# Adaptive-norm attention with a mixture of experts on eight cores: new orders of work, norms on ScalarE, rotary sums from PSUM, no mixing on GpSimd

### Which function is being tuned?

```python
sa, ca, ga, sb, cb, gb = (silu(c) @ wmod) in six parts      # ga, gb kept at least 0.25 from 0
h = layernorm(x) * (1 + ca) + sa
q = h @ Wq                         # 16 heads of 64
k, v = split(h @ Wkv)              # one key and one value head for all 16 heads
q, k = rope(q), rope(k)            # t * cos + rotate_half(t) * sin
attn = softmax(q @ k.T / 8, causal)
x = x + ga * (attn @ v) @ Wo
h = layernorm(x) * (1 + cb) + sb
probs = softmax(h @ gate_w.T)      # 8 experts, the two largest are kept
x = x + gb * sum over experts of comb[e] * (h @ expert_w[e].T + expert_b[e])
```

### Which lines change?

The arithmetic asked of each stage stays the same; engines, places and orders change.

- **Norms.** All three norms of rows are done by ScalarE, as x times the reciprocal root plus a shift. VectorE works out the shift (minus mean times reciprocal root) in a short instruction `shift/s`. Before, VectorE did own rows and key group 0, GpSimd group 1.
- **Rotation on VectorE.** The sine product goes to SBUF first, then the cosine product is written back in place into the PSUM buffer, and the sum reads one operand from PSUM and one from SBUF. The buffer of a query half is free only after the sum (`wait_rotated`). Group 1's keys and tile 1's queries stay with GpSimd.
- **No mixing on GpSimd.** `MIX_BY_POOL` is empty; VectorE mixes tile 0 too, and ScalarE's copy of the experts' results goes.
- **Splits.** Three pairs are unsplit, not one; six are split by GpSimd, not four.
- **First block.** Its scores come in two jobs of two quads, not one of four.
- **Loads.** The second half of the query weights and the small tables go from ScalarE's queue to SyncE's, behind the first keys' rotary table; the queries' rotary table goes to ScalarE's.
- **Fillers and orders.** There are 34 filler matmuls, not 17, eleven of them behind tile 0's experts; all five lists are new.

```diff
-UNSPLIT = {(1, 0)}
-SPLIT_BY_POOL = {(3, 0), (4, 4), (6, 6), (7, 3)}
+UNSPLIT = {(0, 0), (1, 0), (2, 0)}
+SPLIT_BY_POOL = {(1, 1), (3, 3), (4, 0), (5, 0), (7, 1), (7, 3)}
...
-MIX_BY_POOL = {0}
+MIX_BY_POOL = set()
...
     "dve": """
-        stats/2 silu normed/2 mod/0 stats/0 qrope/0/0 qadd/0/0 normed/0 qrope/0/1 stats/1 qadd/0/1 krope/0 kadd/0
...
+        stats/2 silu shift/2 mod/0 stats/0 shift/0 qrope/0/0 stats/1 qrope/0/1 shift/1 qadd/0/0 qadd/0/1 krope/0
...
-    ("sp", "xo"), ("act", "first"), ("sp", "x0"), ("act", "wq0"), ("sp", "rope_q"), ("sp", "rope_k0"), ("act",
-    "wq1"), ("act", "small"), ("sp", "x1"), ("sp", "rope_k1"), ("sp", "mod1"), ("sp", "wo"), ("sp", "we"),
-    ("sp", "eb")]
+    ("sp", "xo"), ("act", "first"), ("sp", "x0"), ("act", "wq0"), ("sp", "rope_k0"), ("act", "rope_q"), ("sp",
+    "wq1"), ("sp", "small"), ("sp", "x1"), ("sp", "rope_k1"), ("sp", "mod1"), ("sp", "wo"), ("sp", "we"), ("sp",
+    "eb")]
...
     n = min(QUADS, 2 * in_bank if width <= BANK else 1)
+    if j == SEQUENCE[0]:
+        n = min(n, QUADS // 2)
+        in_bank = min(in_bank, n)
...
+        def wait_rotated(engine, u, h):
+            if (u, h) in QUERIES_BY_POOL:
+                engine.wait_ge(q_sum[u][h], 1)
+            else:
+                wait_taken(engine, ("q", u, h))
...
-                    for i in range(SLOTS):
-                        last = nc.scalar.activation(normed[:, s, i, :], x_sb[:, s * SLOTS + i, :], ACT.Identity,
+                    for i in range(TILES if s == OWN_ROWS else SLOTS):
+                        from_ = x_own[:, i, :] if s == OWN_ROWS else x_sb[:, s * SLOTS + i, :]
+                        last = nc.scalar.activation(normed[:, s, i, :], from_, ACT.Identity,
                                                     bias=shift[:, s, i:i + 1], scale=rstd[:, s, i:i + 1])
...
-                    nc.vector.tensor_tensor(halved(k_cos[:, g]), halved(parts),
-                                            rope_k[:, in_blocks(g), 0:1, :].to_broadcast([T, SLOTS, 2, HALF]), ALU.mult)
-                    nc.vector.tensor_tensor(halved(k_sin[:, g]), halves_exchanged(parts),
-                                            rope_k[:, in_blocks(g), 1:3, :], ALU.mult)\
+                    link(nc.vector.tensor_tensor(halved(k_sin[:, g]), halves_exchanged(parts), rope_k[:, in_blocks(g), 1:3, :], ALU.mult))
+                    nc.vector.tensor_tensor(halved(parts), halved(parts),
+                                            rope_k[:, in_blocks(g), 0:1, :].to_broadcast([T, SLOTS, 2, HALF]), ALU.mult)\
                         .then_inc(keys_read[g], 1)
...
-                    nc.vector.tensor_tensor(halved(q_cos[:, h]), halved(parts), q_table(u, 0), ALU.mult)
-                    nc.vector.tensor_tensor(halved(q_sin[:, h]), halves_exchanged(parts), q_table(u, 1), ALU.mult).then_inc(free_of(("q", u, h)), 1)
+                    link(nc.vector.tensor_tensor(halved(q_sin[:, h]), halves_exchanged(parts), q_table(u, 1), ALU.mult))
+                    nc.vector.tensor_tensor(halved(parts), halved(parts), q_table(u, 0), ALU.mult).then_inc(q_read[u][h], 1)
```

More of the change, by code:

```diff
@@ new lines @@
+        warm/0/10@3 mod/0@2 warm/1/3@3 xT/2@2 warm/2/2@3 q/0/0@1 warm/3/1@3 q/1/1@3 q/0/1@0 xT/0@2 q/1/0@3
+        warm/4/2@2 kv/0@3 qT/0/0@2 qT/0/1@0 warm/5/2@1 kT/0@1 warm/6/2@2 xT/1@2 qT/1/0@3 scores/0/0@1 kv/1@2
+        scores/0/1@0 scores/1/0@1 scores/2/0@0 mod/1@3 qT/1/1@2 warm/7/1@3 turn/0/0@3 scores/2/1@1 scores/3/0@0
+        turn/1/0@3 pv/0/0 scores/3/1@1 kT/1@3 turn/1/1@2 pv/1/0 gates@2 scores/4/0@0 scores/4/1@1 pv/1/1 turn/2/0@3
+        turn/2/1@2 scores/4/2@0 scores/4/3@1 turn/2/2@3 pv/2/0 scores/5/0@0 turn/3/0@2 pv/2/1 turn/3/1@1 turn/3/2@3
@@ new lines @@
+        router/0@0 turn/7/1@2 pv/6/4 pv/6/5 turn/7/2@1 pv/6/6 turn/7/3@2 pv/7/0 turn/7/4@0 turn/7/5@3 pv/7/1
+        turn/7/6@2 pv/7/2 combT/0@1 turn/7/7@0 pv/7/3 pv/7/4 pv/7/5 pv/7/6 pv/7/7 bias/0@2 expert/0@1 wo/1@3
+        warm/8/7@2 norm2T/1@0 warm/9/2@3 router/1@0 expert/1@1 warm/10/1@3 combT/1@2 warm/11/1@3 bias/1@3""",
+    "act": """
+        silu normed/2 hT/2 normed/0 qraw/1/1 mask hT/0 qraw/1/0 normed/1 qhigh/0/0 vhigh/0 khigh/0 qhigh/0/1 hT/1
+        qhigh/1/0 exp/0/0 kvraw/1 exp/0/1 vhigh/1 exp/1/0 exp/2/0 split/0/0 qhigh/1/1 exp/2/1 split/1/0 exp/3/0
+        khigh/1 split/1/1 exp/3/1 o/0 gates exp/4/0 exp/4/1 split/2/0 split/2/1 o/1 exp/4/2 split/2/2 exp/4/3
+        split/3/0 exp/5/0 split/3/1 split/3/2 o/2 exp/5/1 split/3/3 exp/5/2 split/4/0 exp/5/3 split/4/1 o/3 exp/6/0
+        split/4/2 split/4/3 exp/6/1 split/4/4 exp/6/2 exp/6/3 split/5/0 split/5/1 split/5/2 exp/7/0 split/5/3
+        exp/7/1 o/4 split/5/4 exp/7/2 split/5/5 exp/7/3 split/6/0 split/6/1 o/5 split/6/2 split/6/3 split/6/4 h2T/0
+        split/6/5 split/6/6 split/7/0 split/7/1 split/7/2 o/6 top/0 split/7/3 split/7/4 split/7/5 split/7/6 combT/0
+        split/7/7 o/7 h2T/1 top/1 combT/1""",
@@ L89 @@
     "pool": """
[L90 to L93 removed]
+        rstd/2 rstd/0 rstd/1 qrope/1/0 qrope/1/1 krope/1 norm/0/0 norm/0/1 norm/1/0 norm/2/0 norm/2/1 psplit/1/1
```

79 lines of the change are left out of this document (28 added, 51 removed).

### What does the profiler show before the change?

The page is one execution under the profiler, slowest core; times in us unless marked ns, Lnnn a source line. Parts: engine busy times, 40 slices in busy tenths (PEclk is TensorE's granted clock), DMA queues, the critical chain, the costliest instruction groups (busy, mean ns, idle before and its releaser), DMA issues.

```text
span 109.0 us, 1588 instructions; the slowest of 8 cores (106.9 to 109.0 us)
## 1 busy us (share of the span) xinstructions
PE 90.4 (83%) x487; PEld 70.6 (65%) x487; DVE 85.2 (78%) x195; ACT 64.1 (59%) x142; POOL 70.2 (64%) x62
## 2 busy tenths in 40 slices
PE   5967609858993999999999999999999999914950
PEld 4743109637991787778868888898788886713310
DVE  0438999798879969969999999989777676874852
ACT  0520207475694888889898967948968774141100
POOL 3103580997094695789599999969697494069300
PEclk9999995899999759999999999999999999995555
DMA  2979910000000000000000000000000000000000
GB/s 48 183 198 388 341 60 0 3 0 0 0 6 0 3 0 0 0 0 0 6 0 0 3 0 0 0 6 0 0 0 0 3 0 6 0 3 0 24 0 24
DMA packets 2185, 3.56 MB, mean 33 GB/s; under 512 B 248, under 2 KB 1152, under 8 KB 2176
## 3 DMA queue, kind: packets, MB, share of 16 engines
q1 hardware_dynamic: 1600, 2.59, 7.6%
q10 hardware_dynamic: 576, 0.86, 3.1%
HBM read 3.32 MB, written 0.13 MB: 32 GB/s over the span
## 4 chain that ended last, share of the span: by engine, by line
PE 57%; DVE 17%; issue 8%; DMA 7%; POOL 5%; ACT 4%; ACTq 0%; DVEq 0%; POOLq 0%
PE X L389 18%; PE X L486 13%; DMA wq_sb<-wq_dram 7%; PE O L415 6%; PE O L410 5%; DVE normed L711 4%; PE X L520 3%; DVE q_parts L778 3%; PE X L456 2%; POOL we_g L970 2%; DVE normed L814 2%; PE X L495 2%; ACT P L555 2%; DVE max_neg L681 2%; PE X L449 1%
## 5 line engine op out<-in xcount | busy, mean ns | idle before, releaser
L958 POOL TENSOR_TENSOR P<-P,recips 128x1024 f32<-128x1024 f32 (+4 forms) x22 | 34.5, 1584 | 11.2 <-DVE recips L786 11.1
L555 ACT ACTIVATE P<-X,max_neg 128x128 f32<-128x128 f32 (+7 forms) x32 | 23.6, 742 | 8.6 <-DVE max_neg L681 8.4
L681 DVE TENSOR_REDUCE max_neg<-X 128x1 f32<-128x640 f32 (+7 forms) x22 | 22.6, 1026 | 3.4 <-PE X L389 3.0
L791 DVE TENSOR_TENSOR P_low<-X,P_high 128x512 fp32r<-128x512 f32 x31 | 20.9, 685 | 4.5 <-ACT P_high L622 4.3
L486 PE MATMUL X<-first_sb,P 128*128 128x128 f32 x144 | 20.9, 279 | 0.0
L622 ACT CAST P_high<-X 128x512 fp32r<-128x512 f32 x31 | 17.5, 586 | 3.2 <-PE X L486 2.2
L486 PEld LDWEIGHTS X<-first_sb,P 128*128 128x128 f32 x144 | 16.4, 143 | 3.1 <-DVE P_low L791 0.8
L389 PE MATMUL X<-k_high,q_parts 128*128 128x512 f32 (+3 forms) x48 | 16.7, 402 | 0.5 <-ACT P L555 0.2
L415 PE MATMUL O<-P_low,values 128*128 128x512 f32 x35 | 14.0, 401 | 2.1 <-DVE P_low L791 2.0
L410 PE MATMUL O<-P_high,values 128*128 128x512 f32 x35 | 15.6, 446 | 0.0
L389 PE MATMUL X<-k_low,q_parts 128*128 128x512 f32 (+3 forms) x48 | 14.5, 356 | 0.0
(11 more groups left out here) (126 smaller groups left out, 151.3 us busy)
## 6 DMA issues: line engine op xcount, KB each, us to landing
wq_sb<-wq_dram ACTq DMA_DIRECT2D x2, 256.0 KB, 7.8
x_sb<-x_dram SPq DMA_DIRECT2D x2, 256.0 KB, 7.9
wo_raw<-wo_dram SPq DMA_DIRECT2D x1, 512.0 KB, 9.3
we_raw<-expert_w_dram SPq DMA_DIRECT2D x1, 512.0 KB, 9.6
rope_k<-table_k_dram SPq DMA_DIRECT2D x2, 192.0 KB, 8.5
...
```

The lines of the kernel that those rows point to most:

```text
L555: last = nc.scalar.activation(P[:, at, quad, 0:width], from_[:, base:base + width], ACT.Exp, bias=max_neg[:, at, quad:quad + 1], accum_out ...
L681: nc.vector.tensor_reduce(to, chunks, AX.X, ALU.max, negate=True).then_inc(max_ready, 1)
L791: nc.vector.tensor_tensor(P_low[n % RING][:], X[AT[turned][0]][:, 0:COLS], P_high[n % RING][:], ALU.subtract)\
L958: nc.gpsimd.tensor_tensor(P[:, at, q0:q1, 0:width], P[:, at, q0:q1, 0:width], recips[:, at, q0:q1].unsqueeze(2).to_broadcast([T, q1 - q0, ...
```

### How long did it take before?

| what | value |
|---|---|
| median of 3 runs (lowest to highest) | 111.29 us (110.65 to 112.2) |
| the profiled execution | 110.89 us |
| its span on core 1, the slowest | 109.0 us |
| TensorE busy (matmul) | 90.4 us, 83% |
| VectorE busy | 85.2 us, 78% |
| ScalarE busy | 64.1 us, 59% |
| GpSimd busy | 70.2 us, 64% |
| DMA | 3.56 MB, nearly all in the first 15 us |

### Did it help?

Change in run time: -6.2%.

The changed kernel takes 104.34 us (median of 5 runs, 104.25 to 105.59) against 111.74 for the kernel before (5 runs, 110.65 to 112.72): ratio 0.9375, 95% interval 0.9324 to 0.9426. The forecast was 106.3 with a range of 103.4 to 109.8. The profiled execution is the slowest of the five, 105.59 us; its core 0 spans 103.8 us, the seven others 101.0 to 102.0. Ratios leave out executions in which a whole die ran slower; ranges and medians contain them. I read core 0, which the page shows, and core 3 as one of the others.

A forecast was written before the change was run, and what follows sets the result against it. TensorE and GpSimd were taken as nearly full mid-kernel, with the idle time that matters at both ends. Reaching tile 0's experts sooner (-2.3) and the tail (-2.7) gave -5.0: span 104.0, execution 105.9, plus 0.4 is 106.3 us, range 103.4 to 109.8.

The forecast's parts named there:

- Front, forecast -3.2 us: Front: first scores start at 22.5 us instead of 25.69, from -2.2 (keys' sum earlier), +0.4 and -1.4 (low-part work moved).
- the hold on tile 1's shift: Front, VectorE: tile 1's shift waits for one GpSimd multiply of the second queries, +1.2 us, bounds 0 and 2.5.
- my own test: Middle: the prediction is wrong if the turn of block 7 does not wait for GpSimd.
- the split of (1, 1) ahead of block 3: Middle, GpSimd: a new 1.9 us split makes block 3's first norm start at 41.0 us instead of 39.1.
- GpSimd is not late: Middle rival, 0.14: shift does not wait, split falls in idle time; 2 to 3 us more until TensorE bounds, 103.3 to 104.3.
- the second of my signs of being wrong: Middle: the prediction is wrong if block 3's norm starts before 39 us or after 43.
- 0 in the sum: Middle, TensorE: two more unsplit pairs cost 0.8 us but stand in early gaps, so count 0; 0.8 if gaps are gone.
- the forecast's 1.35 + 0.25: Tail: with the clock held at 1.00 by fillers, experts and mixing gain 1.35 us, transposition and router 0.25.
- my first case: Whole kernel: the forecast itself holds, 104.6 to 107.4 us, chance 0.48.
- Fillers do not hold the clock: Tail rival, 0.17: the added fillers fail to keep the clock up, 1.6 us come back, 107.9 us.
- the front gives nothing: Middle rival, 0.14: GpSimd idles 4.4 us as before, front's gain is lost, only the tail's -1.6 is left, 109.7 us.
- GpSimd makes it slower: Middle rival, 0.07: block 3's norm starts no earlier and extra splits delay later norms, +4.3 - 2.7, 112.9 us.

### Why was the prediction right, and where not?

**Front, forecast -3.2 us.** The first scores of core 0 stand at 22.67, forecast 22.5, but not by the steps forecast. The one that failed is the hold on tile 1's shift: +1.2 in the sum, 0.15 us in all in the trace. I took the neighbour from the trace before, and did not follow GpSimd's wait for the sum of the queries, which the new order puts behind the shift. In-place products cost 0.70 us (forecast 0.7), the sum of the keys 0.69 instead of 1.00, which is 0.3 better than my sum. Against it, ScalarE's norms take 0.41 us each instead of 0.35. From the reciprocal root to the first scores it is 11.1 to 11.7 us on seven cores, where the forecast has 12.53 (22.5 - 9.97). Before, it was 15.7 to 17.4 us over the eight cores; core 1, from which I forecast, had nearly the shortest. Late weights cost nothing on core 3. On core 0 they and the clock made 12.16 us, and that core starts at 10.51 because its rows landed late, which is what brings its scores to the forecast time: luck.

**Middle, 66.5 us from first scores to experts.** The forecast has 89.0 - 22.5 = 66.5, and all eight cores show 66.5. The size is right and the mechanism wrong, by my own test: block 7's turn does not wait for GpSimd (79.44 against 77.74), and with less work for GpSimd the kernel is slower. The failed step is the split of (1, 1) ahead of block 3, 1.9 us in the forecast. Block 3's first norm starts 16.5 us behind the first scores (36.89 on core 3, 39.20 on core 0), where the forecast has 18.5 (41.0 - 22.5) and before it was 16.6 on core 1 and 15.6 on core 3. Of the 1.9 at most 1.0 is seen; the rest fell in time that GpSimd idled anyway, as in the rival "GpSimd is not late". On the seven cores but core 0 that start is before 39 us, the second of my signs of being wrong. From there GpSimd's chain went as forecast (38.6 us with 0.95 idle, against 37.7 + 1.1). It ends 55.1 us behind the first scores, 2.2 sooner than forecast, and TensorE's own order is the bound.

That 66.5 came out exactly is luck: block 7 is turned 56.8 us behind the first scores (forecast 57.6), and from there to the experts it takes 9.8 (forecast 8.96), two errors of 0.8 us that cancel. The products of tile 0's bias (0.4) and the transposition of its expert weights (0.1) now stand in it, and I had left them out.

Against the kernel before, the stretch is 1.8 us longer (64.7 on a core at full clock), although the wait of 2.02 us is gone. That wait stands in the earlier trace rows; I used it for the clock only, and put the unsplit pairs, which take away its low part, at "0 in the sum". Counted from start to start on core 3, TensorE's steps are 3.2 us longer: 0.9 for the two whole pairs, 0.5 for the bias and that transposition, 0.3 for a filler, and 1.5 spread over other steps, most of it turns and mask products, for which I have no reason. The filler is not what lengthens it: in the run without front fillers, this one among them, the stretch is 66.9 us, with more waits for ScalarE's exponentials.

**Tail, forecast -2.7 us.** Measured -3.1 (17.7 to 14.6). The residual sum starts at +4.22 us, forecast +4.32; the norm takes 0.35; the experts 1.96 instead of 3.76. The fillers are worth 1.6 us (16.3 against 14.6), the forecast's 1.35 + 0.25, on a core whose clock falls without them, and nothing on one where it stays (core 5).

**The sum.** 104.0 us of span was forecast; the slowest core of the median run has 102.6. Of the 2.0 us between 106.3 and 104.34, 0.6 lie outside the span: I added 0.4 from the profiled execution to the median, and 0.15 more around the span than there is. The other 1.4 can't be divided, since the median run has no trace. On core 3 of the profiled one (101.5) the front gives 0.8, the tail 0.4 and an earlier start 1.3: core 1 before had its rows late (9.97), and I carried that on, where seven cores now have 8.6 to 9.8. The measured time is at the upper end of the rival "GpSimd is not late" (103.3 to 104.3) and below my first case (104.6 to 107.4). That rival's two conditions came true (the shift did not wait, the split fell mostly in idle time) and TensorE's own work is the bound, but its "2 to 3 us more" from the middle did not come. "Fillers do not hold the clock" fell, and so did "the front gives nothing" and "GpSimd makes it slower".

**What no step had.** I priced the fillers of the front at nothing. Taken out, they cost 2.5 us; added to the kernel with the norm moved, they give 3.2. Core 1's own rows had the sign, 0.63 from 36.4 to 41.0 us behind a wait of 2.02, and I used it against the tail's fillers only. I should also have compared the cores of the kernel before in the front, where core 1 has 0.57 from 16 to 20 us, and core 3 0.75 from 20 to 24. Why one core falls at a gap that another passes unharmed stays open.
